# Softmax layer of a graph network: GpSimd's setup in column pieces over 80 chunks, search fetches every second chunk, group selection on VectorE

**Trace summary.** How to read it: one execution, slowest core, us unless ns; L and a number is a source line. 1 busy time by engine, 2 the same in 40 slices (tenths; PEclk the granted TensorE clock), 3 DMA queues, 4 the chain that set the end, 5 groups by cost and what they waited for, 6 DMA issues and landing times. The chain is left out here.

```text
span 6901.5 us, 151226 instructions
## 1 busy us (share of the span) xinstructions
PE 5628.6 (82%) x42929; PEld 4060.3 (59%) x42929; DVE 6017.5 (87%) x6967; ACT 3105.7 (45%) x5251; POOL 5082.2 (74%) x4693
## 2 busy tenths in 40 slices
PE   5566767676767599997999799979997996968885
PEld 3333434343434366664888588857886896955553
DVE  6799999999999777775999799979997996969996
ACT  4456666666666433332444344434443000015553
POOL 8888777777787466665777677767776676767775
PEclk8788898989898799998999899989998998979998
DMA  4344455555555433333544354434443432422221
GB/s 130 108 141 151 156 162 159 158 161 158 157 162 158 118 100 99 99 100 74 116 117 117 86 113 116 117 84 116 117 116 85 74 77 54 78 46 53 53 53 35
DMA packets 828464, 754.20 MB, mean 109 GB/s; under 512 B 309932, under 2 KB 573443, under 8 KB 828128
## 3 DMA queue, kind: packets, MB, share of 16 engines
q1 hardware_dynamic: 451696, 349.41, 20.2%
q10 hardware_dynamic: 239904, 314.25, 12.9%
q0 software_dynamic: 136784, 89.56, 9.5%
HBM read 431.74 MB, written 320.93 MB: 109 GB/s over the span
## 5 line engine op out<-in xcount | busy, mean ns | idle before, releaser
L668 POOL DMA_INDIRECT xg<-node_table,idx x3196 | 3051.1, 955 | 1188.4 <-issue 880.6
L981 PE MATMUL psum<-kw_sb,arena 128*128 128x256 f32 x6528 | 1821.3, 381 | 0.0
L933 PE MATMUL psum<-arena 128*128 128x144 bf16 x22644 | 1544.0, 227 | 192.2 <-ACT arena L799 122.6
L933 PEld LDWEIGHTS psum<-arena 128*128 128x128 bf16 x22644 | 1457.5, 98 | 301.4 <-issue 241.6
L1309 DVE TENSOR_REDUCE arena<-arena 128x64 f32<-128x1024 f32 x1020 | 1234.4, 1210 | 206.2 <-PE psum L951 205.9
L1300 DVE TENSOR_TENSOR arena<-psum,xg 128x1024 f32<-128x1024 f32 x1020 | 1238.3, 1214 | 93.8 <-PE psum L982 53.7
L551 POOL DMA_INDIRECT xg<-in_x_rep,idx x816 | 1122.4, 1376 | 252.8 <-issue 216.4
L981 PEld LDWEIGHTS psum<-kw_sb,arena 128*128 128x128 f32 x6528 | 1004.4, 192 | 388.0 <-issue 98.6
L1140 DVE TENSOR_TENSOR_SCAN arena<-arena 128x1026 f32<-128x1026 f32 x408 | 948.6, 2363 | 102.6 <-POOL arena L562 102.3
L869 PE MATMUL psum<-arena,wa_sb 128*128 128x512 f32 x816 | 572.0, 840 | 510.8 <-DVE arena L1113 446.0
L808 ACT COPY arena<-psum 128x128 f32<-128x128 f32 x714 | 187.9, 263 | 1695.3 <-PE psum L958 1621.9
(11 more groups left out here) (211 smaller groups left out, 6220.8 us busy)
## 6 DMA issues: line engine op xcount, KB each, us to landing
softmax_sums<-arena ACTq DMA_DIRECT2D x204, 1024.0 KB, 5.5
arena<-edge_hidden SPq DMA_DIRECT2D x612, 256.0 KB
arena<-start_mask SPq DMA_DIRECT2D x204, 256.0 KB, 3.9
edge_hidden<-arena ACTq DMA_DIRECT2D x204, 256.0 KB
xg<-node_table,idx POOLq DMA_INDIRECT x3196
running_sums<-arena ACTq DMA_DIRECT2D x714, 64.0 KB
arena<-src_key SPq DMA_DIRECT2D x408, 96.0 KB
arena<-ef_parts SPq DMA_DIRECT2D x1224, 21.0 KB
```

What stands on the lines that cost most here:

```text
L668: pool.indirect_dma_start(xg3[:, b, k * F:(k + 1) * F], None, tables[p], bass.IndirectOffsetOnAxis(ap=idx3[:, b, k:k + 1], axis=0)).then_i ...
L933: last = te.matmul(ps_g(p, b, k), hot[b][:, (j * m + k) * P:(j * m + k + 1) * P], xs[part][:, j * GF:(j + 1) * GF], start=(j == 0 and part ...
L981: te.matmul(o, hb[q][:, k * P:(k + 1) * P], kw3_sb[:, :], start=True, stop=False)
```

**Starting point.**

| what | value |
|---|---|
| median of 3 runs (lowest to highest) | 6,899.28 us (6,897.95 to 6,900.02) |
| the profiled execution's own time, and its span | 6,903.34 us, 6,901.5 us |
| busy over the span: VectorE, TensorE, GpSimd, ScalarE | 6,017.5, 5,628.6, 5,082.2, 3,105.7 us |
| VectorE busy in 200 to 300, 400 to 500, 700 to 800 us | 66.03, 91.98, 98.72 us of 100 |
| GpSimd busy in the same stretches | 87.77, 87.58, 80.04 us of 100 |
| one chunk of the softmax layer, late in it (VectorE, start to start) | 10.35 us |
| end of VectorE's last scan of the layer | 2,282.45 us |
| GpSimd's setup groups other than L631, L633 and L644 (L539 to L542 and L588 to L627, first 700 us), busy | 63 us |

**Computes.**

```python
def _L0_gnn_ref(feat, efeat, W_msg, b_msg, W_attn, b_attn, src, dst):
    w_m = (efeat @ W_msg + b_msg).reshape(E, in_f, -1)
    w_a = (efeat @ W_attn + b_attn).reshape(E, in_f, -1)
    h_src = feat[src][:, :, None]
    e1 = w_m * h_src
    e2 = w_a * h_src
    seg_max = jax.ops.segment_max(e2, dst, num_segments=N)
    ex = jnp.exp(e2 - seg_max[dst])
    denom = jax.ops.segment_sum(ex, dst, num_segments=N)
    attn = ex / denom[dst]
    ft = jax.ops.segment_sum(e1 * attn, dst, num_segments=N)
    return ft.sum(axis=1)
x = _layernorm(x + _L0_gnn_ref(x, edge_attr_16, ...), axis=-1)
x = _layernorm(x + _L1_gnn_ref(x, edge_attr_6, ...), axis=-1)   # 4 rounds of messages
x = _layernorm(x + _L2_gnn_ref(x, edge_index, ...), axis=-1)    # 2 rounds
x = _layernorm(x + _L3_gnn_ref(x, edge_attr_6, ...), axis=-1)   # 1 round
```

**Patch.** The setup steps on GpSimd are cut into eighths of the columns (the biases into quarters of 256 columns) and placed one piece a chunk in chunks 4 to 84; the search fetches are placed in every second chunk from 86 to 134. The written-out part of GpSimd's pipeline grows from 48 to 136 chunks, that of the queue engine SyncE from 16 to 36. The group comparison leaves GpSimd: VectorE does it as one instruction after the last chunk, ahead of the division. `s_f` and `s_g` move to other memory.

```diff
-        s_f, s_g = (within(extra + (2 + k) * T, T).bitcast(i32) for k in range(2))
+        s_f, s_g = (ends[:, k * T:(k + 1) * T].bitcast(i32) for k in range(2))
...
-                if c == 8:
-                    sp.wait_ge(marks_made, 2)
+                if c == 28:
+                    sp.wait_ge(marks_made, 1)
...
-            pipeline(sp, [(load_idx0, 0), (load_l0, 4), (load_others, 4), (turn_ef, 4)], lead=16)
+            pipeline(sp, [(load_idx0, 0), (load_l0, 4), (load_others, 4), (turn_ef, 4)], lead=36)
             sp.wait_ge(marks_stored, 16 * 2)
-            sp.wait_ge(sel_made, 1)
+            sp.wait_ge(groups_made, 1)
...
+                k = (c - 4) % 8
+                eighth = slice(k * T // 8, (k + 1) * T // 8)
                 if c == 4:
                     pool.wait_ge(edges_loaded, 16 * 5)
-                    done(g.tensor_tensor(prv_i, row_i, prv_i, ALU.subtract))
-                    g.tensor_scalar(keep_h, prv_i, 0.0, None, ALU.is_equal).then_inc(marks_made, 1)
-                if c == 5:
-                    done(g.tensor_scalar(end_f, src_i, float(GROUP * P), float(P), ALU.is_ge, ALU.mult))
-                    done(g.tensor_scalar(key_f, src_i, float(2 * GROUP * P), float(P), ALU.is_ge, ALU.mult))
...
+                if 4 <= c < 12:
+                    done(g.tensor_tensor(prv_i[:, eighth], row_i[:, eighth], prv_i[:, eighth], ALU.subtract))
+                    done(g.tensor_scalar(keep_h[:, eighth], prv_i[:, eighth], 0.0, None, ALU.is_equal))
+                if 12 <= c < 20:
+                    done(g.tensor_scalar(end_f[:, eighth], src_i[:, eighth], float(GROUP * P), float(P), ALU.is_ge, ALU.mult))
+                    done(g.tensor_scalar(key_f[:, eighth], src_i[:, eighth], float(2 * GROUP * P), float(P), ALU.is_ge, ALU.mult))
...
+                if 20 <= c < 28:
+                    done(g.tensor_tensor(key_f[:, eighth], key_f[:, eighth], end_f[:, eighth], ALU.add))
+                    done(g.tensor_tensor(key_f[:, eighth], key_f[:, eighth], tmp_i[:, eighth], ALU.add))
+                    done(g.tensor_copy(key_h[:, eighth], key_f[:, eighth]))
...
+                if 35 <= c < 35 + 4 * 8:
+                    step = (c - 35) % 8
+                    at = slice((c - 35) // 8 * W, (c - 35) // 8 * W + W)
+                    if step in (0, 1):
+                        whole, left = (bias_f, bias_r)[step], bias_r
+                        done(g.tensor_copy(bias_p[step][:, at], whole[:, at]))
+                        done(g.tensor_tensor(left[:, at], whole[:, at], bias_p[step][:, at], ALU.subtract))
...
-                if 13 <= c < 19:
-                    at = slice((c - 13) * T // 6, (c - 12) * T // 6)
-                    hits = ends[:, 0:T // 6 * GROUP].bitcast(i32).rearrange("p (t g) -> p t g", g=GROUP)
-                    done(g.tensor_tensor(hits, places[:, :].unsqueeze(1).broadcast_to([P, T // 6, GROUP]),
-                                         s_f[:, at].unsqueeze(2).broadcast_to([P, T // 6, GROUP]), ALU.subtract))
-                    done(g.tensor_scalar(sel[:, at, :], hits, 0.0, None, ALU.is_equal))
-                if c == 19:
-                    pool.sem_inc(sel_made, 1)
+                if 68 <= c < 76:
+                    done(g.tensor_scalar(s_f[:, eighth], s_p[:, eighth], float(GROUP * P), -float(GROUP), ALU.is_ge, ALU.mult))
+                    done(g.tensor_scalar(s_g[:, eighth], s_p[:, eighth], float(2 * GROUP * P), -float(GROUP), ALU.is_ge, ALU.mult))
+                if 76 <= c < 84:
+                    done(g.tensor_tensor(s_f[:, eighth], s_f[:, eighth], s_i[:, eighth], ALU.add))
+                    done(g.tensor_tensor(s_f[:, eighth], s_f[:, eighth], s_g[:, eighth], ALU.add))
+                if c == 84:
+                    pool.sem_inc(groups_made, 1)
 
             def find_near(c, b, r):
-                if not (isinstance(c, int) and 20 <= c < 20 + HI):
+                if not (isinstance(c, int) and 86 <= c < 86 + 2 * HI and c % 2 == 0):
                     return
...
-                h = c - 20
+                h = (c - 86) // 2
...
-            pipeline(pool, [(gather0, 0), (weigh, 4), (split_ef, 4), (side, 0), (find_near, 0)], lead=48)
+            pipeline(pool, [(gather0, 0), (weigh, 4), (split_ef, 4), (side, 0), (find_near, 0)], lead=136)
...
+            dve.wait_ge(groups_made, 1)
+            done(v.tensor_tensor(sel[:, :, :], places[:, :].unsqueeze(1).broadcast_to([P, T, GROUP]),
+                                 s_f.unsqueeze(2).broadcast_to([P, T, GROUP]), ALU.is_equal))
             dve.wait_ge(loaded, 16 * N_LOADS)
```

More of the change, by code:

```diff
@@ L332, in gnn_resnorm @@
         start_made, start_stored = sem("start_made"), sem("start_stored")
-        bits_made, marks_made, marks_stored, sel_made = sem("bits_made"), sem("marks_made"), sem("marks_stored"), sem("sel_made")
+        bits_made, marks_made, marks_stored, groups_made = sem("bits_made"), sem("marks_made"), sem("marks_stored"), sem("groups_made")
         setup_chain, side_chain = sem("setup_chain"), sem("side_chain")
@@ L536, in done @@
                 pool.wait_ge(side_chain, n_side)
[L538 to L542, removed]
             def gather0(c, b, r):
@@ L593, in side @@
-                if c == 6:
-                    pool.wait_ge(bits_made, 1)
[L595 to L598, removed]
-                    pool.wait_ge(loaded, 16 * N_LOADS)
[L600 to L603, removed]
+                if 4 <= c < 12:
+                    done(g.tensor_tensor(prv_i[:, eighth], row_i[:, eighth], prv_i[:, eighth], ALU.subtract))
+                    done(g.tensor_scalar(keep_h[:, eighth], prv_i[:, eighth], 0.0, None, ALU.is_equal))
@@ new lines, in side @@
+                if 12 <= c < 20:
+                    done(g.tensor_scalar(end_f[:, eighth], src_i[:, eighth], float(GROUP * P), float(P), ALU.is_ge, ALU.mult))
+                    done(g.tensor_scalar(key_f[:, eighth], src_i[:, eighth], float(2 * GROUP * P), float(P), ALU.is_ge, ALU.mult))
+                if c == 20:
+                    pool.wait_ge(bits_made, 1)
+                if 20 <= c < 28:
+                    done(g.tensor_tensor(key_f[:, eighth], key_f[:, eighth], end_f[:, eighth], ALU.add))
+                    done(g.tensor_tensor(key_f[:, eighth], key_f[:, eighth], tmp_i[:, eighth], ALU.add))
+                    done(g.tensor_copy(key_h[:, eighth], key_f[:, eighth]))
@@ new lines, in side @@
+                if c == 27:
+                    pool.sem_inc(marks_made, 1)
+                if c == 28:
+                    pool.wait_ge(loaded, 16 * N_LOADS)
+                if c in (28, 29):
+                    done(g.tensor_copy(w1_p[:, c - 28, :], w1_f[:, :]))
+                    done(g.tensor_tensor(w1_f[:, :], w1_f[:, :], w1_p[:, c - 28, :], ALU.subtract))
+                if c == 30:
+                    done(g.tensor_copy(w1_p[:, 2, :], w1_f[:, :]))
+                if 30 <= c < 33:
+                    done(g.tensor_scalar(w1_p[:, c - 30, :], w1_p[:, c - 30, :], part_row[c - 30], None, ALU.mult))
@@ L604, in side @@
+                if c == 33:
                     done(g.tensor_tensor(w1_p[:, 0, :], w1_p[:, 0, :], w1_p[:, 1, :], ALU.add))
                     done(g.tensor_tensor(w1_sb[:, :], w1_p[:, 0, :], w1_p[:, 2, :], ALU.add))
[L606 to L610, removed]
@@ L611, in side @@
-                if c == 10:
-                    done(g.tensor_copy(bias_p[2], bias_r))
-                    done(g.tensor_tensor(part_rows[:, :], ident[:, 0:3], ident[:, 32:35], ALU.add))
[L614 to L617, removed]
-                    pool.sem_inc(consts_made, 1)
@@ L619, in side @@
[L619 to L625, removed]
+                if c == 34:
+                    done(g.tensor_tensor(part_rows[:, :], ident[:, 0:3], ident[:, 32:35], ALU.add))
@@ new lines, in side @@
+                if 35 <= c < 35 + 4 * 8:
[5 more added lines that the diff above has]
+                        done(g.tensor_tensor(left[:, at], whole[:, at], bias_p[step][:, at], ALU.subtract))
+                    if step == 2:
+                        done(g.tensor_copy(bias_p[2][:, at], bias_r[:, at]))
+                    if step in (3, 4, 5):
+                        done(g.tensor_scalar(bias_p[step - 3][:, at], bias_p[step - 3][:, at], part_rows[:, step - 3:step - 2], None, ALU.mult))
+                    if step == 6:
+                        done(g.tensor_tensor(bias_p[0][:, at], bias_p[0][:, at], bias_p[1][:, at], ALU.add))
+                    if step == 7:
+                        done(g.tensor_tensor(bias_rows[:, :, :].rearrange("p n w -> p (n w)")[:, at], bias_p[0][:, at], bias_p[2][:, at], ALU.add))
@@ L626, in side @@
+                if c == 35 + 4 * 8:
+                    pool.sem_inc(consts_made, 1)
                     pool.wait_ge(start_stored, 16)
                     done(g.tensor_copy(places[:, :], iota[:, 0:GROUP]))
-                if 13 <= c < 19:
-                    at = slice((c - 13) * T // 6, (c - 12) * T // 6)
```

(12 more changed lines are left out.)

**Forecast.** VectorE was taken to set the softmax layer's pace, its one real loss a 102.3 us wait for GpSimd. With 65 to 80 us of that gone and 1 us charged for the comparison, it forecast 6,828 us, range 6,802 to 6,868.

**After the run.** Slower: a run takes 0.91% more time than it did.

| | before | after |
|---|---|---|
| median (lowest to highest), 4 runs each | 6,898.87 us (6,897.95 to 6,900.02) | 6,961.29 us (6,960.23 to 6,962.86) |
| span of the profiled execution | 6,901.5 us | 6,959.5 us |
| end of VectorE's last scan of the layer | 2,282.45 us | 2,334.68 us |
| from there to the first step of the division | 24.8 us | 30.9 us |

The changed kernel takes 1.0091 times as long (95% interval 1.0073 to 1.0108): slower by 62 us. The spans differ by 58.0 us: 52.2 us arise in the chunks and 6 us at the layer's end.

What follows compares the result with a forecast made beforehand.

Steps and rivals of the forecast that it cites:

- The pieces cost their columns and 15 us for some 100 more instructions: GpSimd's setup in the softmax layer: cutting it into roughly 100 more small instructions adds an estimated 15 us.
- A chunk has 0.77 us to spare, and what exceeds it adds up: GpSimd's wait for ScalarE ahead of L562, 156.2 us over 204 chunks, is its spare time; excess work delays VectorE.
- All the loss is the 102.3 us of waiting: VectorE's second scan at L1140 waits 102.3 us for GpSimd's product, the one real loss; 65 to 80 us go.
- The search fetches fit into every second chunk: GpSimd's search fetches (L644), 60.1 us, belong to the remaining 123 us, spread over 130 chunks that spare about 100 us.
- The comparison on VectorE costs 1 us, as it lies in a wait: One comparison of 7,344 columns, 8.5 us, lies where VectorE waits 8.97 us for ScalarE; charged 1 us.
- The way to a slower time: Pieces collide with VectorE: some 130 lose 1.6 us each, 210 us more on GpSimd, about 7,020 us; slower 0.04.

**Why the prediction failed: small pieces on GpSimd each last as long as the scan they meet.**

The forecast was 6,828 us; the kernel took 6,961 us, 62 us more than before. Point by point:

- *The pieces cost their columns and 15 us for some 100 more instructions.* This step failed, and it decided the sign; the 15 us had no row behind it. Cut into eighths and quarters, the setup kept GpSimd busy for 219.9 us where whole columns took 63: 157 us more, not 15. GpSimd's instructions that read SBUF, the large on-chip memory, and VectorE's scans with both operands there hold each other up, so a piece that meets a scan lasts about as long as the scan, 2.1 to 3.0 us, however small it is. Three runs show it. With the setup in whole columns again, and all else of the change kept, the kernel took 6,833 us, 129 us less. With 128 comparisons of a single column added to that, it took 6,976 us; with 128 one-column fills, which read nothing, 6,866 us. The Trainium skill, "SBUF — State Buffer", section "Who interferes with whom", says "A DVE instruction with two SBUF inputs contends with a GpSimd instruction that reads SBUF", and not with one that only writes. The runs agree: the comparisons on the two lines took 1.68 and 1.15 us on average, the fills 0.10. One by one, the comparisons that overlapped such a scan took 2.08 to 2.30 us and the others 0.21 to 0.25, while fills beside a scan took 0.10 to 0.12.
- *A chunk has 0.77 us to spare, and what exceeds it adds up.* Too simple in both directions. The spare time was divided over all 204 chunks, but all except 3 of its 156 us lie behind the first 700 us, so an undisturbed chunk spares 1.0 us. A GpSimd that keeps step multiplies while VectorE reads PSUM, TensorE's result memory, and the scans stretch only its fetches. Once late, its product holds up the scans too: a pair of scans that it overlapped by over 0.8 us took 5.2 to 7.2 us instead of 4.48, while pairs that met only small instructions took at most 5.14. The first cast behind the product, every fourth chunk, then takes 1.4 instead of 0.3 us. So one piece a chunk kept 80 chunks at 12.6 us where 10.35 is possible, while whole columns were paid for in 16 chunks. Nor does spacing cure it: with the pieces in every second chunk the kernel took 6,973 us, and each piece cost 2.1 us on average.
- *All the loss is the 102.3 us of waiting.* Mis-sized. The scans' own busy time, 949 us, also held delay: 204 undisturbed pairs of 4.48 us are 914. By chunk periods over 10.35 us the kernel before lost 141 us, the changed one 192, the one with the setup in whole columns 61. The wait did fall after the change, to 76 us, but the scans grew by 74.
- *The search fetches fit into every second chunk.* Right where GpSimd keeps step: with whole columns a search fetch takes 0.99 us, so all 25 cost 25 us and not the 60.1 they took before, and chunks 88 to 136 run at 10.35 us. The same instructions behind the pieces take 1.92 us and their chunks 10.53 us (11.06 in every fourth); the lateness outlives its cause, as in the first 1,600 us GpSimd waits less than 1 us in all for ScalarE ahead of its products.
- *The comparison on VectorE costs 1 us, as it lies in a wait.* It took 7.81 us, near the 8.5 forecast, but the division began 6 us later, since a fetch that ScalarE waits for took 7.41 us beside it.
- *The way to a slower time.* The prediction named this collision, at 210 us more on GpSimd and 7,020 us, and gave a slower time 0.04. The sign and the mechanism were those; 157 us were found in the setup. The row that held it, a 128x112 cast at 1.21 us on one line and 0.42 us on another, was given too little weight: the long cast lies directly behind the product, where the pieces were to go.

The longer written-out program has no part in it: with it alone the kernel took 6,906 us, 0.9997 times the kernel before (0.9988 to 1.0007). Not settled: how the 74 us that the variant with whole columns gains on the kernel before divide between the group comparisons that left GpSimd and the spread search fetches; why with every second chunk some stretches ran at 10.9 and others at 11.9 us; and what cutting alone costs, as no run kept the pieces but packed them into few chunks.

**What to carry to other kernels.**

Work cut into small pieces is not spread thinly if a piece waits for a neighbour's instruction: price a piece by the longest instruction that it can meet, and read that price off instructions of the same shape with very different means. On an engine that only just keeps step, one compact backlog that is paid once can be cheaper than many small delays that keep it late. When a wait shrinks, look at the busy time of the instruction that waited: a hold-up can move into it.

**What the runs showed of the hardware.**

- A GpSimd comparison of one column took 2.08 to 2.30 us where it overlapped a VectorE scan with two operands in SBUF, and 0.21 to 0.25 us elsewhere; a fill of one column took 0.09 to 0.13 us, beside such scans too.
- The hold-up goes both ways: the pair of scans took 5.2 to 7.2 us where GpSimd's product overlapped it by over 0.8 us, and 4.48 us without. Fetches alone did not lengthen it (at most 4.51 us).
- Indirect fetches issued by GpSimd are held up as well: 0.95 us alone, up to 3.1 us beside a scan, 7.41 us beside the 7.81 us comparison.
- After a GpSimd instruction whose end is waited for, the next fetch began 0.80 us later, against mostly 0.30 us or less otherwise.
